# An audio tower on one Trainium2 chip: head values by fp32 column groups, drives of later heads on GpSimd, step-by-step tables, row groups in full attention

## The chip, the cores and the metric

The kernel runs on the eight cores of one Trainium2 chip, batch element b on core b, with nothing exchanged between the cores. Each core has TensorE (matrix products), VectorE, ScalarE and GpSimd, which follow instruction streams of their own and meet at semaphores, and SyncE, whose queue issues the loads and the store. The metric is the device time of the slowest core in microseconds. Tiles have 128 partitions; SBUF holds the data, and PSUM, eight banks of 512 fp32 per partition, takes the matmuls' results. GpSimd has no access to PSUM in this kernel.

## The reference, cut to what matters

The tower is a tokenizer over 367 frames followed by eight layers with residuals. Two of them are touched. The first is an attention whose heads keep a complex state, a linear recurrence over the frames (`phazor` in the names). For each of the 8 heads, k, q and v are 32 wide; the outer product of k and v drives a 32 x 32 complex state, which turns and decays in each frame, and q reads its real part:

```python
h = h + _L0_attn_ref(_layernorm(h, axis=-1), L0_attn_wq_w, ..., L0_attn_phazor, L0_attn_phazor_init,
                     L0_attn_last_conv_init)
```

The second is a plain softmax attention with 8 heads of width 16:

```python
Q = jnp.einsum('bnd,hdk->bhnk', latent, q_proj) + q_bias[None, :, None, :]
K = jnp.einsum('bnd,hdk->bhnk', latent, k_proj) + k_bias[None, :, None, :]
V = jnp.einsum('bnd,hdk->bhnk', latent, v_proj) + v_bias[None, :, None, :]
S = jnp.einsum('bhqk,bhmk->bhqm', Q, K) / D_K ** 0.5
P = jax.nn.softmax(S, axis=-1)
out = jnp.einsum('bhqm,bhmk->bhqk', P, V)
return out.transpose(0, 2, 3, 1).reshape(b, n, d) @ out_w.T
```

## The kernel before, in words

The layers are stages that run one after the other (`tokenize`, `phazor_attention`, an expert layer, a selective scan, another expert layer, `full_attention`, and three more). Within a stage each engine has a program of its own, written out by hand, whose order is fixed; an engine that waits holds up everything behind it in its program.

The complex-state stage spreads the 32 x 32 state of a head over 8 tiles of 128 lanes (four value columns j by 32 key rows in each). The 367 frames are cut into 8 spans of 46, so there are 64 steps n = (h, c). A step works like this. GpSimd's `drive` (L698) multiplies u, the product of k and v on the lanes, with a table of 46 drive factors, real and imaginary part. VectorE runs two scans over the span with the decays (L801), multiplies their result with the table of turns (L772), makes the two start terms of the next span (L807), then makes one tile of u, twelve tiles ahead (`make_u`, L765), and multiplies the finished part of the step before with q (`with_q`, L781). TensorE adds the two parts of a step with the identity (`add_parts`, L518) and, a head later, sums the tiles' rows (`sum_rows`, L532); at the end it multiplies with the output weights.

The values v reach the lanes in two moves: `fill_v_rows` and `leave_rest` (L492 to L502) leave each head's 32 rows as three bf16 parts whose sum is the fp32 value, which ScalarE copies (`copy_part`, L602), and `fill_v` (L509) spreads them by one bf16 matmul per tile with a matrix of ones (`to_lanes`). Three helper tables for that are made in the tokenizer by VectorE (L329 to L332).

The tables of turns, drives and carries are made per pair of heads (`TurnTables`): levels 1, 2, 4, 8 by GpSimd in one go ahead of an even head, the products of levels 16 and 32 and of the drives by ScalarE (`table_products`, L130 and L145), the sums by GpSimd (L123, L124, L151). For the first head GpSimd makes all of it in the tokenizer, for the second VectorE makes the turns at the start of the stage, before the first u.

`full_attention` holds q as two groups of four heads with 32 rows per head, and k as eight copies of 128 rows of which only the head's 32 are not zero. So each score product (`scores` L1567, `scores_t` L1577) contracts over all 128 rows. A unit is two heads of one chunk, two matmuls into two banks out of three pairs. Eight plain units come first, for the maxima (VectorE, L1699), then transposed and plain ones alternate, then the rest of the transposed ones, which ScalarE exponentiates (L1688).

## Time and profile before

| | us |
|---|---|
| median of three timed runs | 723.35 |
| lowest and highest of them | 722.58, 749.86 |
| profiled execution, its own time | 716.83 |
| span of its slowest core, first to last instruction | 714.7 |
| VectorE busy | 518.0 |
| TensorE busy (matmuls) | 547.9 |
| ScalarE busy | 319.1 |
| GpSimd busy | 241.4 |

The rows further down are of core 1 of the profiled execution, in microseconds from the first instruction. PE is TensorE, PEld its weight loads, DVE VectorE, ACT ScalarE and POOL GpSimd. An fp32 matmul is two instructions on TensorE. L with a number is a line of the kernel. Busy times of TensorE are modelled by the profiler, and PEclk is the granted clock as a share of 2.4 GHz.

### The profile page before, as it was taken

The numbers are of one execution on the slowest core, as the hardware profiler recorded it, in microseconds if no ns is written. First come the engines' busy times: TensorE is split into PE (matmuls) and PEld (weight loads), VectorE is DVE, ScalarE is ACT, GpSimd is POOL, SyncE is SP. The second block draws the span as 40 slices with busy tenths as digits, with TensorE's granted clock in tenths as the row PEclk, the third lists the DMA queues.
The fourth block names the chain that finished last, engine by engine and source line by source line (L and its number), as shares of the span: only waits on it lengthen the run. The fifth ranks groups of instructions, "written<-read, shape, count | busy, mean of one in ns | idle before, by whom it ended". The sixth has DMA issues, their size and how long they took to land. (4 is left out here: it accounts for less than half of the span.)

```text
span 714.7 us, 7457 instructions; the slowest of 8 cores (710.5 to 714.7 us)
## 1 busy us (share of the span) xinstructions
PE 547.9 (77%) x2298; PEld 315.2 (44%) x2298; DVE 518.0 (72%) x963; ACT 319.1 (45%) x682; POOL 241.4 (34%) x262
## 2 busy tenths in 40 slices
PE   6776777787777789894377779996999366668997
PEld 3322333343332446552133337785654211126776
DVE  6689999999999985656999993785531797703311
ACT  4356344544510000615456542540223499974542
POOL 6896684593672700201466640220400000000000
PEclk9969999999998959999599999997899855558999
DMA  5400000000000000840000000000700000000000
GB/s 122 119 2 0 0 0 1 0 1 0 0 1 0 0 0 1 232 145 1 1 0 0 1 0 1 1 1 0 238 0 1 0 1 0 1 0 1 1 1 11
DMA packets 8121, 15.89 MB, mean 22 GB/s; under 512 B 3889, under 2 KB 6674, under 8 KB 7314
## 3 DMA queue, kind: packets, MB, share of 16 engines
q1 hardware_dynamic: 8082, 15.42, 7.4%
q8 instruction: 18, 0.29, 0.2%
q14 instruction: 21, 0.17, 0.1%
HBM read 15.23 MB, written 0.19 MB: 22 GB/s over the span
## 5 line engine op out<-in xcount | busy, mean ns | idle before, releaser
L518 PE MATMUL ps<-phz_state,ident 128*128 128x368 f32 x256 | 106.4, 542 | 14.1 <-DVE phz_z L781 13.2
L698 POOL TENSOR_TENSOR phz_state<-phz_u,phz_drive 128x736 f32<-128x736 f32 x64 | 101.4, 1619 | 42.2 <-DVE phz_u L765 39.1
L801 DVE TENSOR_TENSOR_SCAN ps<-ps,phz_state 128x384 f32<-128x384 f32 x128 | 115.4, 948 | 0.1
L518 PEld LDWEIGHTS ps<-phz_state,ident 128*128 128x128 f32 x256 | 48.4, 209 | 50.5 <-issue 27.2
L1790 PE MATMUL ps<-wave_wav,wave_pick 128*32 128x367 f32 x256 | 42.8, 819 | 35.2 <-ACT wave_wav L1814 35.2
L1138 POOL TENSOR_TENSOR ssm_h<-ssm_u,ssm_b_lane 128x734 f32<-128x734 f32 x32 | 51.7, 1620 | 31.8 <-DVE ssm_hc L1204 17.6
L772 DVE TENSOR_TENSOR phz_state<-ps,phz_turn 128x736 f32<-128x736 f32 x64 | 59.2, 925 | 2.2
L1212 DVE TENSOR_TENSOR_SCAN ssm_h<-ps,ssm_h 128x734 f32<-128x734 f32 x32 | 53.7, 1679 | 1.7 <-POOL ssm_h L1138 1.3
L509 PE MATMUL ps<-phz_v_parts,phz_to_lanes 96*128 96x367 bf16 x64 | 21.2, 345 | 42.8 <-DVE phz_u L765 42.8
L1071 PE MATMUL ps<-ssm_hc,ident 128*128 128x367 f32 x128 | 47.0, 492 | 0.0
L1298 PEld LDWEIGHTS ps<-moe_w,moe_hid 128*128 128x128 f32 x384 | 45.2, 192 | 3.8 <-issue 0.5
L1900 POOL MEMSET win_mask<- 128x256 f32 x1 | 0.3, 311 | 137.5 <-issue 137.5
L532 PE MATMUL ps<-phz_z,phz_row_pick 128*128 128x367 f32 (+3 forms) x160 | 46.7, 426 | 0.0
L1298 PE MATMUL ps<-moe_w,moe_hid 128*128 128x128 f32 x384 | 45.4, 275 | 0.3 <-DVE moe_acc L1450 0.3
L1288 PE MATMUL ps<-normed,moe_w 128*128 128x367 f32 x128 | 42.6, 476 | 0.5 <-DVE normed L402 0.5
L130 ACT ACTIVATE phz_prod<-phz_turn 128x32 f32<-128x32 f32 (+1 forms) x192 | 41.8, 308 | 1.0 <-POOL phz_turn L124 0.9
L1341 ACT ACTIVATE moe_hid<-ps,moe_b 128x367 f32<-128x367 f32 x64 | 33.7, 565 | 19.1 <-PE ps L1288 18.2
L765 DVE SCALAR_TENSOR_TENSOR phz_u<-ps,phz_vb,phz_k_rep 128x367 f32<-128x367 f32 x64 | 37.3, 592 | 4.2 <-PE ps L509 4.2
L1790 PEld LDWEIGHTS ps<-wave_wav,wave_pick 128*32 128x32 f32 x256 | 9.6, 159 | 67.3 <-ACT wave_wav L1814 44.2
L509 PEld LDWEIGHTS ps<-phz_v_parts,phz_to_lanes 96*128 96x128 bf16 x64 | 6.0, 98 | 71.5 <-DVE phz_u L765 62.0
L781 DVE TENSOR_TENSOR phz_z<-ps,phz_q_rep 128x368 f32<-128x368 f32 x64 | 34.1, 533 | 3.4 <-PE ps L518 3.4
L602 ACT CAST phz_v_parts<-ps 32x367 bf16<-32x367 f32 x24 | 11.0, 458 | 53.4 <-PE ps L502 42.9
(428 smaller groups left out, 1037.8 us busy)
## 6 DMA issues: line engine op xcount, KB each, us to landing
moe_w<-in_moe_w SPq DMA_DIRECT2D x4, 2048.0 KB
moe_w<-in_moe_w SPq DMA_DIRECT2D x2, 1024.0 KB, 8.5
phz_wk<-in_wk_w SPq DMA_DIRECT2D x1, 512.0 KB, 5.5
phz_wq<-in_wq_w SPq DMA_DIRECT2D x1, 512.0 KB, 6.5
moe_gamma<-in_moe_gamma SPq DMA_DIRECT2D x1, 512.0 KB
moe_b<-in_moe_b SPq DMA_DIRECT2D x1, 512.0 KB
tok_w<-in_tok_kernel SPq DMA_DIRECT2D x1, 256.0 KB, 3.6
ssm_w_in<-in_ssm_w_in SPq DMA_DIRECT2D x1, 256.0 KB, 2.7
```

The source lines that it names most:

```text
L130: ins = self.nc.scalar.activation(self.products(c, m)[:, :, tile, :], self.turn[:, :, tile, 0:m], ACT.Copy, scale=self.turn[:, c, tile, n ...
L518: ins = nc.tensor.matmul(g.ps[:, Z_BANK, 0:TILES * SPAN].rearrange("p (a c) -> p a c", c=SPAN), g.ident[:, :], state[h % 2][:, part, c, :, ...
L532: ins = nc.tensor.matmul(g.ps[:, ACC_BANK, frames], g.row_pick[:, at:at + DIM], z[h % 2][:, t, frames], start=(first and t == 0), stop=(h ...
L698: ins = nc.gpsimd.tensor_tensor(state[h % 2][:, :, c, :, TERMS:], u[h % 2][:, :, c * SPAN:(c + 1) * SPAN].unsqueeze(1).broadcast_to(shape) ...
L772: tt(state[h % 2][:, :, c, :, TERMS:], scanned_state()[:, :, :, TERMS:], g.turn_tab[pair % TABLES][:, :, side * TILES:(side + 1) * TILES, ...
L801: nc.vector.tensor_tensor_scan(g.ps[:, STATE_BANK + part, 0:SCANNED], decays(h), mine, 0.0, ALU.mult, ALU.add).then_inc(scanned, 1)
L1071: ins = nc.tensor.matmul(g.ps[:, Y_BANKS[k], 0:FRAMES], g.ident[:, :], hc[st % RING][:, k, :], start=(st == 0), stop=(st == states - 1))
L1138: nc.gpsimd.tensor_tensor(h[st % 4][:, :, :], u[:, :, :], b_lane[st % RING][:, :].unsqueeze(1).broadcast_to([DIM, parts, FRAMES]), ALU.mul ...
L1212: nc.vector.tensor_tensor_scan(flat, d_a[st % sides], flat, 0.0, ALU.mult, ALU.add).then_inc(scanned, 1)
L1288: nc.tensor.matmul(g.ps[:, k, 0:FRAMES], w.w1[:, e, k * DIM:(k + 1) * DIM], x[:, 0:FRAMES], start=True, stop=True).then_inc(up_ready, 1)
L1298: ins = nc.tensor.matmul(out, hid[e % 2][:, k, c * DIM:(c + 1) * DIM], w.w2[:, e, k, :], start=(k == 0), stop=(k == inner - 1))
L1790: ins = nc.tensor.matmul(g.ps[group * rows:(group + 1) * rows, SUM_BANK, 0:FRAMES], g.wave_pick[:, part, n * rows:(n + 1) * rows], wav[b % ...
```

## The change

In the complex-state stage:

- v is no longer split into bf16 parts. `fill_v` makes a tile by four fp32 matmuls, each with one weight column repeated 32 times, into the four groups of 32 PSUM partitions. The rows, the parts, their copies and the helper tables are gone.
- VectorE makes u only for the tiles 0 to 15 (heads 0 and 1). For the others ScalarE copies v with its bias into a ring of four SBUF tiles (`read_v`), and GpSimd multiplies with k (`make_u` in its program), eight tiles ahead.
- `sum_rows` puts the tiles' rows in four column groups of 32 as well; the output weights are loaded by four loads with their rows reordered to suit.
- The drive table of the first head is made at the start of the stage by GpSimd. VectorE makes only the small levels of the second head's turns; the rest goes through ScalarE's products and GpSimd's sums. The tables of a later pair are made in slices between the steps, in the order that is written out below.
- The two scans of a step raise one semaphore instead of two.

In `full_attention`, k is held like q, two groups of 128 rows, and a score product contracts over its head's 32 rows, in that head's row group. The zeroing of k and the copies by head go.

```diff
@@ tokenize, GpSimd and VectorE
-            done, tables = Steps(pool, table_step), TurnTables(nc, g, 0, slice(0, TILES))
-            tables.turns(done)
-            pool.wait_ge(params_loaded, 48)
-            tables.drives(done)
-            pool.wait_ge(decays_ready, 1)
-            tables.carries()
+            TurnTables(nc, g, 0, slice(0, TILES)).turns(Steps(pool, table_step))
...
-            dve.wait_ge(g.phz_loaded, 16 * 10)
...
+            dve.wait_ge(g.phz_loaded, 16 * 12)
@@ phazor_attention, sizes
+    ON_VECTOR = 2 * TILES
+    LEAD = TILES + 2
+    LANE_RING = 4
+    COLUMNS = 4
+    JOBS = HEADS // 2
...
+    def slices_up_to(job, stage):
+        if job == 0:
+            return stage + 1
+        return 4 + 16 * (job - 1) + (0, 8, 12)[stage]
@@ TensorE
+            def fill_k(h):
+                wait_from(pe, q_read, h - 1)
...
+            def fill_q(h):
+                pe.wait_ge(k_read, min(h + 2, HEADS) if h else 1)
+                wait_from(pe, q_read, h)
...
+            def fill_v(n):
+                if n <= TILES:
+                    wait_from(pe, first_u, n - 1)
+                elif n <= ON_VECTOR:
+                    pe.wait_ge(first_u, n)
+                else:
+                    pe.wait_ge(v_read, n - ON_VECTOR)
                 h, t = divmod(n, TILES)
+                for a in range(PER_TILE):
+                    j = h * WIDTH + t * PER_TILE + a
+                    ins = nc.tensor.matmul(g.ps[a * WIDTH:(a + 1) * WIDTH, v_bank(n), 0:FRAMES],
+                                           g.wv[:, j:j + 1].broadcast_to([DIM, WIDTH]), g.normed[:, 0:FRAMES], start=True,
+                                           stop=True)
+                ins.then_inc(v_filled, 1)
...
             for n in range(steps):
                 h, c = divmod(n, SPANS)
+                if n + LEAD < LANE_TILES:
+                    fill_v(n + LEAD)
                 add_parts(n)
                 if c == 1 and h + 2 < HEADS:
                     fill_k(h + 2)
                 if c == 2 and h + 1 < HEADS:
                     fill_q(h + 1)
+                if c in (2, 4) and h:
+                    begin = (c - 2) // 2 * COLUMNS
+                    sum_rows(h - 1, by_column[begin:begin + COLUMNS])
@@ ScalarE
+            def read_v(n):
+                act.wait_ge(v_filled, n + 1)
+                wait_from(act, u_done, n - ON_VECTOR - LANE_RING + 1)
+                nc.scalar.activation(v_lane[n % LANE_RING][:, :], g.ps[:, v_bank(n), 0:FRAMES], ACT.Identity,
+                                     bias=g.vbias[:, n:n + 1]).then_inc(v_read, 1)
...
+            def products(job, stage, tiles):
+                act.wait_ge(levels_ready, 3 * (job - 1) + stage + 1)
+                if stage == 0:
+                    act.wait_ge(tables_done, job + 1 if job > 1 else 1)
...
             act.wait_ge(pads_set, 1)
             spread_decay(0)
             read_k(0)
             read_k(1)
+            second_products(0)
             read_q(0)
             spread_decay(1)
+            second_products(1)
+            second_products(2)
+            products(1, 0, range(PAIR))
+            for n in range(steps):
+                h, c = divmod(n, SPANS)
                 pair, side = divmod(h, 2)
+                if ON_VECTOR <= n + LEAD < LANE_TILES:
+                    read_v(n + LEAD)
+                if c == 0 and h and h + 1 < HEADS:
+                    spread_decay(h + 1)
+                if c == 1 and h + 2 < HEADS:
                     read_k(h + 2)
+                if c == 2 and h + 1 < HEADS:
                     read_q(h + 1)
...
+                if pair + 1 < JOBS:
+                    if not side:
+                        products(pair + 1, 1, range(2 * c, 2 * c + 2))
+                    elif c < SPANS // 2:
+                        products(pair + 1, 2, range(4 * c, 4 * c + 4))
+                if pair + 2 < JOBS and side and c >= SPANS // 2:
+                    at = 4 * (c - SPANS // 2)
+                    products(pair + 2, 0, range(at, at + 4))
@@ GpSimd
+            def make_u(n):
+                h, t = divmod(n, TILES)
+                if t == 0:
+                    pool.wait_ge(k_read, h + 1)
+                    pool.wait_ge(drive_done, (h - 1) * SPANS)
+                pool.wait_ge(v_read, n - ON_VECTOR + 1)
+                nc.gpsimd.tensor_tensor(u[h % 2][:, t, 0:FRAMES], v_lane[n % LANE_RING][:, :], k_rep[h % 2][:, :], ALU.mult
+                                        ).then_inc(u_done, 1)
...
+            def large_sums(job, stage):
+                pool.wait_ge(products_ready, slices_up_to(job, stage))
+                TurnTables(nc, g, job).level_sums(LARGE_LEVELS[stage]).then_inc(levels_ready, 1)
+            def finish(tables):
+                tables.drive_sum(0)
+                tables.drive_sum(1)
+                tables.carries().then_inc(tables_done, 1)
+            done(first.drive_products())
+            finish(first)
+            pool.wait_ge(tables_done, 1)
+            for n in range(steps):
+                h, c = divmod(n, SPANS)
                 pair, side = divmod(h, 2)
+                job = pair + 1
+                drive(h, c)
+                if h and n + TILES < LANE_TILES:
+                    make_u(n + TILES)
+                if (h, c) in ((0, 0), (0, 2)):
+                    stage = c // 2
+                    pool.wait_ge(products_ready, slices_up_to(0, stage))
+                    second.level_sums(LARGE_LEVELS[stage]).then_inc(second_levels, 1)
+                if (h, c) == (0, 1):
+                    small_levels(1, SMALL_LEVELS[:2])
+                if (h, c) == (0, 3):
+                    small_levels(1, SMALL_LEVELS[2:])
+                if (h, c) == (0, 5):
+                    pool.wait_ge(products_ready, slices_up_to(0, 2))
+                    finish(second)
+                    pool.wait_ge(tables_done, 2)
+                if job < JOBS:
+                    if not side and c == (0 if pair else SPANS - 1):
+                        large_sums(job, 0)
+                    if side and c == 0:
+                        large_sums(job, 1)
+                    if side and c == 5:
+                        pool.wait_ge(products_ready, slices_up_to(job, 2))
+                        finish(TurnTables(nc, g, job))
+                        pool.wait_ge(tables_done, job + 2)
+                if job + 1 < JOBS and side:
+                    if c == 1:
+                        small_levels(job + 1, SMALL_LEVELS[:2])
+                    if c == 2:
+                        small_levels(job + 1, SMALL_LEVELS[2:])
@@ VectorE
-                if n + LEAD < LANE_TILES:
+                if n + LEAD < ON_VECTOR:
                     make_u(n + LEAD)
@@ full_attention
-        k = s.sb("k", [DIM, heads, PADDED])
+        k = [s.sb(f"k{n}", [DIM, PADDED]) for n in range(groups)]
...
                 for i in range(2):
-                    ins = nc.tensor.matmul(g.ps[:, bank + i, 0:FRAMES], q[n][:, c * DIM:(c + 1) * DIM],
-                                           k[:, n * per + r + i, 0:FRAMES], start=True, stop=True)
+                    mine = block_of(r + i)
+                    ins = nc.tensor.matmul(g.ps[:, bank + i, 0:FRAMES], q[n][mine, c * DIM:(c + 1) * DIM], k[n][mine, 0:FRAMES],
+                                           start=True, stop=True)
...
-                for r in range(per // 2):
-                    mine = block_of(r)
-                    nc.vector.tensor_scalar(k[mine, n * per + r, :], g.ps[mine, PROJ_BANKS[n][1], 0:PADDED],
-                                            w.qk_bias[mine, 1, n:n + 1], None, ALU.add).then_inc(k_read, 1)
+                nc.vector.tensor_scalar(k[n][:, :], g.ps[:, PROJ_BANKS[n][1], 0:PADDED], w.qk_bias[:, 1, n:n + 1], None, ALU.add
+                                        ).then_inc(k_read, 1)
```

## Rows read from the trace of the kernel before

**Rows 1.** Busy time by stretch: length, PE, PEld, DVE, ACT, POOL, PEclk, DMA.

```profile
42.90:72.30 29.40, 18.78 (x46) 8.54 (x46) 29.11 (x47) 19.19 (x83) 22.46 (x18) 0.83 0.00 0
...
248.70:278.90 30.20, 27.42 (x75) 15.87 (x76) 26.54 (x41) 0.00 (x0) 0.00 (x0) 0.72 0.00 1
...
505.50:556.30 50.80, 47.64 (x209) 27.23 (x208) 18.09 (x27) 15.45 (x21) 2.45 (x1) 1.00 0.15 53
```

**Rows 2.** VectorE in order of time: start, duration, line, what, idle before.

```profile
42.92 1.81 DVE L801 TENSOR_TENSOR_SCAN ps<-ps,phz_state 128x384 f32<-128x384 f32 x2
...
53.67 1.81 DVE L801 TENSOR_TENSOR_SCAN ps<-ps,phz_state 128x384 f32<-128x384 f32 x2
...
57.41 1.80 DVE L801 TENSOR_TENSOR_SCAN ps<-ps,phz_state 128x384 f32<-128x384 f32 x2
...
239.16 1.80 DVE L801 TENSOR_TENSOR_SCAN ps<-ps,phz_state 128x384 f32<-128x384 f32 x2
...
242.38 1.80 DVE L801 TENSOR_TENSOR_SCAN ps<-ps,phz_state 128x384 f32<-128x384 f32 x2
...
278.37 0.54 DVE L781 TENSOR_TENSOR phz_z<-ps,phz_q_rep 128x368 f32<-128x368 f32 x1 [1.66 <-PE ps L518]
```

**Rows 3.** End of the tokenizer and VectorE's small levels, in order of time.

```profile
22.55 0.54 DVE L402 TENSOR_TENSOR normed<-normed,ps 128x367 f32<-128x367 f32 x1 [1.03 <-PE ps L377]
...
24.21 0.20 POOL L159 TENSOR_TENSOR phz_carry<-phz_turn,phz_neg_r 128x8 f32<-128x8 f32 x1
...
28.09 0.22 DVE L124 TENSOR_TENSOR phz_turn<-phz_state 128x64 f32<-128x64 f32 x1
```

**Rows 4.** TensorE: two lines in order of time, and the wave stage's group (busy, mean ns).

```profile
46.70 2.66 PE L518 MATMUL ps<-phz_state,ident 128*128 128x368 f32 x4
...
544.36 0.85 PE L1593 MATMUL ps<-att_probs,att_va 128*32 128x384 f32 x8
...
L1790 PE MATMUL ps<-wave_wav,wave_pick 128*32 128x367 f32 x256 | 42.8, 819 | 35.2 <-ACT wave_wav L1814 35.2
```

**Rows 5.** GpSimd in order of time.

```profile
38.10 0.97 POOL L151 TENSOR_TENSOR phz_drive<-phz_state 128x368 f32<-128x368 f32 x1
...
40.86 7.88 POOL L698 TENSOR_TENSOR phz_state<-phz_u,phz_drive 128x736 f32<-128x736 f32 x5
...
79.76 3.45 POOL L151 TENSOR_TENSOR phz_drive<-phz_prod 128x736 f32<-128x736 f32 x2 [5.43 <-ACT phz_prod L145]
...
84.00 0.24 POOL L107 COPY phz_turn<-phz_unit 128x32 f32<-128x32 f32 x1
...
90.46 1.61 POOL L698 TENSOR_TENSOR phz_state<-phz_u,phz_drive 128x736 f32<-128x736 f32 x1
...
102.58 0.74 POOL L123 TENSOR_TENSOR phz_turn<-phz_prod 128x256 f32<-128x256 f32 x1 [2.48 <-ACT phz_prod L130]
```

**Rows 6.** ScalarE's table products of one level, in order of time.

```profile
42.30 6.94 ACT L130 ACTIVATE phz_prod<-phz_turn 128x32 f32<-128x32 f32 x32
```

**Rows 7.** Two lines by themselves: duration min/median/max in ns.

```profile
L827 POOL TENSOR_TENSOR ssm_bc_rest<-ssm_bc_rest,ssm_bc_mid x1: 1048/1048/1048, 338.0 to 338.0; 96x367 f32<-96x367 f32 x1
...
L1277 POOL TENSOR_TENSOR moe_base<-moe_x_rows,moe_b x8: 993/1367/1373, 447.0 to 481.8; 128x384 f32<-128x384 f32 x8
```

**Rows 8.** TensorE's last row sums of the stage, in order of time.

```profile
278.17 3.70 PE L532 MATMUL ps<-phz_z,phz_row_pick 128*128 128x92 f32 x32
```

**Rows 9.** Full attention in order of time: plain scores, a maximum, shift of q, transposed scores.

```profile
511.30 8.90 PE L1567 MATMUL ps<-att_k,att_q 128*128 128x367 f32 x28
...
520.24 0.93 DVE L1699 TENSOR_REDUCE att_neg_max<-ps 128x2 f32<-128x734 f32 x1 [0.31 <-PE ps L1567]
521.20 0.56 DVE L1704 TENSOR_TENSOR att_q<-att_q,ps 128x384 f32<-128x384 f32 x1
...
538.02 2.85 PE L1577 MATMUL ps<-att_q,att_k 128*128 128x384 f32 x8 [0.65 <-DVE att_q L1704]
```

More of the change, by code:

```diff
@@ L37 @@
 TABLES = 3
-V_PARTS = 3
 TERMS = 2
@@ new lines, in make_u, with small_levels @@
+            def make_u(n):
[6 more added lines that the diff above has]
+                                        ).then_inc(u_done, 1)
+            def small_levels(job, levels):
+                tables = TurnTables(nc, g, job, prod=small_prod)
+                if levels[0] == SMALL_LEVELS[0]:
+                    wait_from(pool, turned, 2 * SPANS * (job - TABLES + 1))
+                    tables.begin(done)
+                for n in levels:
+                    done(tables.level_products(n))
+                    ins = tables.level_sums(n)
+                    if n == SMALL_LEVELS[-1]:
+                        ins.then_inc(levels_ready, 1)
+                        pool.wait_ge(levels_ready, 3 * (job - 1) + 1)
+                    else:
+                        done(ins)
@@ L753, in _ @@
             dve.wait_ge(pads_set, 1)
-            second = TurnTables(nc, g, 0, slice(TILES, PAIR), nc.vector, second_prod)
-            second.turns(Steps(dve, second_step))
-            second.carries().then_inc(second_turned, 1)
+            done = Steps(dve, second_step)
+            tables = TurnTables(nc, g, 0, slice(TILES, PAIR), nc.vector, second_prod)
+            tables.begin(done)
+            for n in SMALL_LEVELS:
+                done(tables.level_products(n))
+                ins = tables.level_sums(n)
+                if n != SMALL_LEVELS[-1]:
+                    done(ins)
+            ins.then_inc(second_small, 1)
             def make_u(n):
@@ L1576, in scores_t @@
                 for i in range(2):
[L1577 removed]
+                    mine = block_of(r + i)
+                    ins = nc.tensor.matmul(g.ps[:, bank + i, 0:PADDED], k[n][mine, m * DIM:(m + 1) * DIM], q[n][mine, :],
                                            start=True, stop=True)
```

267 lines of the change are left out of this document (70 added, 197 removed).

## The prediction

> **What bounds the kernel now.** The program is a row of stages on each core, with no waiting between cores, so I read busy time by stretch first [rows 1]: the reader is to see that the change touches two stages with different limits. In the 8-head stage, of which the first head's stretch is shown, VectorE is busy 29.1 of 29.4 us, TensorE 18.8, ScalarE 19.2, GpSimd 22.5. In the full-attention stretch TensorE is busy 47.6 of 50.8 us. So in the first a microsecond off VectorE counts, in the second one off TensorE.
>
> Then VectorE in order of time [rows 2]. One of the 64 steps of the recurrence lasts 57.41 - 53.67 = 3.74 us while it also makes a tile of u, and 242.38 - 239.16 = 3.22 us in the last 12 steps, which make none. The first scan starts at 42.92 and the last product with q ends at 278.37 + 0.54 = 278.91: 236.0 us, of which 52 x 3.74 + 12 x 3.22 = 233.1 are steps and 2.9 are late stalls. Nothing that GpSimd, ScalarE or TensorE do in between is waited for; all of them have slack now, and the question is whether they keep it.
>
> **The 8-head stage: what is removed.** VectorE makes u only for tiles 0 to 15: ten ahead of the loop (before: twelve), six in steps 0 to 5. So 46 steps fall from 3.74 to 3.22: 46 x 0.52 = -23.9 us.
>
> **Its beginning.** GpSimd now makes no drive table in the tokenizer, whose last instruction was its carry product, ending at 24.41, while the normalized input was ready at 23.09 [rows 3]; with half a microsecond to the next stage it starts at about 23.6 instead of 24.7. The three table copies that VectorE loses there, and the two more loads on SP's queue, lie ahead of waits that end later; I cost them at nothing. VectorE makes only the four small levels of the second tables ahead of u: these ended at 28.31, 3.6 us after the stage's start [rows 3]. Tiles of v are now four fp32 matmuls into four column groups. The nearest row is attention's product with the probabilities: eight instructions (four matmuls) in 0.85 us [rows 4], about 0.8 in a row. At that price the first u starts at 27.3, tiles 2 to 7 follow at TensorE's 0.8, and q's matmul and two tiles without a second bank (1.4 us each) bring the tenth u to about 36.3. That is the first scan, 6.6 us earlier. The other bound is the wave stage at the lower clock level (1.2 GHz): 42.8 us for 128 matmuls, 1.34 us per four [rows 4], which gives 41.3. I take 36.3, because TensorE has little idle time here.
>
> **A new wait in head 0.** This is the largest cost. TensorE's fill_q(1) stands in step 2 and waits for k_read 3, thus ScalarE's read_k(2). ScalarE's loop has products(1, 1, ...) ahead of that, at step (0,0), and this waits for levels_ready 2, which GpSimd gives by large_sums(1, 0) behind its drive (0,7). Counted from GpSimd's first drive, at 33.4 (eight u done), GpSimd has: eight drives at 7.88/5 = 1.58 plus one small copy, 12.8; four small levels, 90.46 - 84.00 = 6.5; the second table's two levels of sums, 1.8 (half the width of the 0.74 us sums), its drive sums 2 x 0.97 and four carries (the 0.7 between the drive sums' end at 83.2 and the copy at 84.00), 2.6; large_sums(1, 0), 2 x 0.70 = 1.4 [rows 5]. Together 25.1, so 58.5. ScalarE adds four products at 6.94/32 = 0.22 [rows 6] and the read, 1.5; TensorE, idle until then, does q and the v tile at the lower level, 2.6: tile 13 is there at 62.7. VectorE wants it in step 3, at 36.3 + 3 x 3.74 + 2.7 - 0.5 = 49.8. Behind its make_u(13) its whole loop is queued. So VectorE stands for 13 us (11 to 14, the lower end with TensorE at its upper level).
>
> **GpSimd in the odd heads.** A step of GpSimd is a drive, 1.58, and from head 1 a u. For a 367-wide product on GpSimd the rows give 0.97 (368 wide) [rows 5], 1.05 for a 367-wide line, and 1.37 for 384 in the expert stage [rows 7]; I take 0.95, by the width and as the first of them stands in this stage; below, half of the 736-wide drive, 0.8, is the bound. So 2.53 against VectorE's 3.22: alone that is no bound. But heads 1 and 3 carry the tables too: large_sums 1.4, small levels 6.5, drive sums and carries 3.45 + 0.7 = 4.2. And GpSimd can't run far ahead, since u of tile n+8 waits for ScalarE's read, TensorE's v and VectorE's turn of two steps before, and large_sums(job, 1) waits for ScalarE's last slice of the step before: I find 0.6 us of lead left behind it. Then steps 1 and 2 need 2 x 2.53 + 6.5 = 11.6 of GpSimd where VectorE takes 6.4: it stands 4.6. Two steps win back 1.4, and the drive sums cost 4.2 - 0.7 - 1.4 = 2.1 more. That is 6.7 per head, twice; head 5 has no small levels, four steps ahead of its sums give 2.8 + 0.6 of lead, and 0.1 is left. Heads 2 and 4 lose 0.3 each at their first large_sums. Sum 14 us; 8 more with u at 1.37, 2 less with u at 0.8.
>
> The Trainium skill speaks against this move: "GPSIMD Engine Reference", section 3, has VectorE about twice as fast in elementwise work of two inputs, 4497 ns against 2293 at 2048 elements. The rows agree (0.97 on GpSimd, 0.52 on VectorE). An estimate by width from that page, 0.81 us, would make the sum 2 us lower.
>
> **The end.** The last row sums are 32 instructions in 3.70 us, most behind the last product with q [rows 8]. In column groups they overlap by four, as [rows 4] show: about 1.0, of which 2.0 is gained on the path.
>
> The stage: 6.6 earlier; loop -23.9 + 13 + 14 = +3.1, less 1.5 of late stalls that lighter row sums spare; end -2.0. Together -7.0 us.
>
> **Full attention.** Scores become K = 32 products in two row groups and two banks. Two matmuls take 8.90/7 = 1.24 us of TensorE now (28 instructions are seven pairs) [rows 9]. The trace has no row groups; the bounds are no overlap, 1.24, and one matmul's time, 0.62; I take 0.78, by the column groups of [rows 4]. The eight maxima then go at VectorE's 0.93 plus a gap, 0.95 instead of 1.24; the first scores start 0.4 earlier, since k is one copy per group; the shift of q, ended at 521.76, ends at 518.7. From there each transposed and plain pair takes 1.6 instead of 2.5: the seventh transposed pair starts at about 530.0 instead of 538.02, with the maxima's turn and second shift between. The last six pairs save 6 x 0.46 = 2.8. Sum -10.8; -0.5 at no overlap, -13 at full. ScalarE, busy 15.5 of 50.8 us there [rows 1], keeps up with its exponentials. The zeroing of k on GpSimd was waited for by nothing.
>
> "TensorE: Matmul & The Clock Gate", part 3, of the Trainium skill lets matmuls in different row groups start some 4 ns apart, so that two cost little more than one; by it the gain would be the 13. No row here shows it.
>
> **Sum.** The profiled execution took 716.83 us. 716.8 - 7.0 - 10.8 = 699.0, 2.5% less; the median of the timed runs, 723.35, is 6.5 above that execution, and times the same ratio it gives 705.4. I forecast 705, its own range 697 to 713 (u at 1.37 us, late first scan, or pairs at 0.62).
>
> **Rivals.**
> The waits don't bind: GpSimd's tables run beside the drives or ScalarE gets to k earlier. For it: GpSimd is idle for 7 of 29.4 us in head 0 now [rows 1]; against it: the queue orders above are fixed. Without head 0's 13 us: 692. Chance 0.10.
>
> Row groups don't overlap: attention gives 0.5 instead of 10.8. For it: no row shows two row groups at work. Against: column groups overlap. 716. Chance 0.15.
>
> GpSimd's u costs 1.37 as in [rows 7] and the first scan comes at 41 as well: +13: 718. Chance 0.10.
>
> Slower: TensorE falls to its lower level in heads 1 to 6. The granted clock was 0.83 in head 0 and 0.72 in head 7 [rows 1]. At 1.2 GHz a step needs 2.66 for the two parts [rows 4], 1.34 for the tile of v, and 0.65 for a share of k, q and row sums: 4.6 against VectorE's 3.22, about 1.2 more than with the stalls above. Over half of 56 steps that is +34, so 739; it decides from 18 / 1.2 = 15 such steps, where the whole gain is gone. Against it: at 2.4 GHz a step needs half of that, 2.3 of 3.22, a larger share than the 18.8 of 29.4 of head 0 now, and a slow TensorE would be busy all the time. Chance 0.07.
>
> The forecast keeps 0.58.
>
> **How the numbers follow.** About 2% (14 us) is what a measurement of this kernel can tell from no change, so faster means under 709. Forecast: three quarters of 0.58 lie there, and all of the first rival: 0.53. Within 2%: the rest of the forecast and two rivals, 0.40. Slower: 0.07. The range leaves out the slow rival and the far half of the first: 690 to 722.
>
> **What would show it.** Right: the first scan near 36; VectorE idle for 11 to 14 us ahead of its fourteenth u; GpSimd's u near 0.95 us; VectorE waiting for drives in steps 2, 3 and 6 of heads 1 and 3, 6 to 7 us per head; steps of 3.22 elsewhere; attention's transposed pairs near 0.8 and its end 11 us closer to its start. Wrong: a loop without the gap in head 0, drives late in every step, TensorE's clock near 0.5 in heads 1 to 6, or score pairs still at 1.24.

## The result: 1.1% slower where 2.5% faster was forecast

| us | before | after |
|---|---|---|
| median of four runs each | 723.19 | 730.74 |
| lowest | 722.58 | 726.67 |
| span of core 1 in the profiled execution | 714.7 | 717.2 |

The ratio of after to before is 1.0106, with a 95% interval of 1.0073 to 1.0139: slower, by 7.6 us of 720, and no change by the mark of 2%. In every run of the changed kernel four or five of the eight cores had a mean granted clock of TensorE of 0.80 to 0.84 and took 721 to 732 us, while the others took 714 to 721 at 0.85 or 0.86; the rows below are of core 1, one of the latter, on which the kernel lost only 2.5 us.

The two halves of the change went apart. On core 1 the residual sum of the 8-head stage starts 15.0 us later. Before, and after:

```profile
283.96 0.60 DVE L817 SCALAR_TENSOR_TENSOR hidden<-ps,phz_ob,hidden 128x367 f32<-128x367 f32 x1 [5.06 <-PE ps L590]
```

```profile
298.92 0.60 DVE L802 SCALAR_TENSOR_TENSOR hidden<-ps,phz_ob,hidden 128x367 f32<-128x367 f32 x1 [2.70 <-PE ps L540]
```

From there the stages between run as before on this core (211.7 us to the residual sum ahead of full attention, 212.0 before), and full attention takes 47.6 us instead of 59.8. First VectorE in order of time (start, duration, line, idle before), from the normalized input to the first scan, to be laid beside [rows 2, 3]:

```profile
23.65 0.54 DVE L389 TENSOR_TENSOR normed<-normed,ps 128x367 f32<-128x367 f32 x1 [1.87 <-PE ps L364]
...
27.10 0.18 DVE L123 TENSOR_TENSOR phz_turn<-phz_state 128x32 f32<-128x32 f32 x1
27.32 2.82 DVE L114 TENSOR_TENSOR phz_state<-phz_turn 128x128 f32<-128x128 f32 x2
30.17 0.93 DVE L122 TENSOR_TENSOR phz_turn<-phz_state 128x64 f32<-128x64 f32 x1
31.03 0.99 DVE L123 TENSOR_TENSOR phz_turn<-phz_state 128x64 f32<-128x64 f32 x1
...
36.55 0.60 DVE L750 SCALAR_TENSOR_TENSOR phz_u<-ps,phz_vb,phz_k_rep 128x367 f32<-128x367 f32 x1 [0.62 <-PE ps L475]
...
43.14 0.96 DVE L785 TENSOR_TENSOR_SCAN ps<-ps,phz_state 128x384 f32<-128x384 f32 x1
```

and GpSimd beside it:

```profile
27.12 2.87 POOL L135 TENSOR_TENSOR phz_prod<-phz_turn,phz_init 128x736 f32<-128x736 f32 x2 [7.66 <-remote]
30.07 1.87 POOL L150 TENSOR_TENSOR phz_drive<-phz_prod 128x368 f32<-128x368 f32 x2
```

VectorE's last small level ended 0.22 after 28.09 in [rows 3]; here it ends at 32.0. Its two products take 2.82 us together while GpSimd makes its own two in 2.87, and its two sums 0.93 and 0.99 while GpSimd makes its two in 1.87. The level before, ahead of GpSimd's start, went at its usual 0.18. TensorE, which waits for u, idles 4.83 us meanwhile, and in the next 6 us its granted clock is 0.53, close to the lower of its two levels (1.2 GHz is 0.50). Its next tiles of v, and its window from 32 to 38 us (PEclk is the third column from the end):

```profile
32.59 6.67 PE L475 MATMUL ps<-normed,phz_wv 128*32 128x367 f32 x48 [4.83 <-DVE phz_u L750]
...
32.00:38.00 6.00, 5.41 (x40) 1.60 (x40) 3.06 (x7) 3.50 (x16) 0.58 (x4) 0.53 0.18 74
```

From the loop, VectorE's groups between 34 and 305 us (busy, mean ns, idle before and what ended it):

```profile
L785 DVE TENSOR_TENSOR_SCAN ps<-ps,phz_state 128x384 f32<-128x384 f32 x128 | 115.5, 948 | 22.7 <-POOL phz_state L645 22.7
L767 DVE TENSOR_TENSOR phz_z<-ps,phz_q_rep 128x368 f32<-128x368 f32 x64 | 34.2, 534 | 4.6 <-PE ps L485 4.1
L750 DVE SCALAR_TENSOR_TENSOR phz_u<-ps,phz_vb,phz_k_rep 128x367 f32<-128x367 f32 x14 | 8.4, 599 | 19.5 <-PE ps L475 19.4
```

Of the 19.5 us, 5.3 lie ahead of the first scan. The other 14.2 are head 0's wait (0.95, 1.88, 9.75 and 1.61 us ahead of the twelfth to the fifteenth u; the forecast had all of it ahead of the fourteenth). The forecast's chain is there, link by link:

```profile
64.25 0.74 POOL L123 TENSOR_TENSOR phz_turn<-phz_prod 128x256 f32<-128x256 f32 x1
...
65.03 0.94 ACT L129 ACTIVATE phz_prod<-phz_turn 128x28 f32<-128x28 f32 x4 [3.51 <-POOL phz_turn L123]
65.88 0.55 ACT L552 ACTIVATE phz_k_rep<-ps,phz_kb 128x367 f32<-128x367 f32 x1
...
66.47 1.59 PE L461 MATMUL ps<-normed,phz_wq 128*128 128x367 f32 x2 [7.87 <-ACT phz_k_rep L552]
68.00 1.45 PE L475 MATMUL ps<-normed,phz_wv 128*32 128x367 f32 x8
...
69.51 0.60 DVE L750 SCALAR_TENSOR_TENSOR phz_u<-ps,phz_vb,phz_k_rep 128x367 f32<-128x367 f32 x1 [9.75 <-PE ps L475]
```

The 22.7 us ahead of scans are late drives: 7.3, 2.5, 7.1, 1.5 and 4.3 us in heads 1 to 5. Head 5 has no small levels to make; GpSimd and then VectorE there:

```profile
210.31 0.67 POOL L122 TENSOR_TENSOR phz_turn<-phz_prod 128x224 f32<-128x224 f32 x1 [2.86 <-ACT phz_prod L129]
...
222.00 0.98 POOL L661 TENSOR_TENSOR phz_u<-phz_v_lane,phz_k_rep 128x367 f32<-128x367 f32 x1 [1.32 <-ACT phz_v_lane L565]
...
227.33 3.46 POOL L150 TENSOR_TENSOR phz_drive<-phz_prod 128x736 f32<-128x736 f32 x2 [1.12 <-ACT phz_prod L144]
...
233.26 1.81 DVE L785 TENSOR_TENSOR_SCAN ps<-ps,phz_state 128x384 f32<-128x384 f32 x2 [3.82 <-POOL phz_state L645]
```

GpSimd is not short of time in this head; it stands waiting for ScalarE three ways, and has no lead left when its drive sums come.

Full attention, from the residual sum ahead of it to its own. Before:

```profile
495.97 0.54 DVE L1479 TENSOR_TENSOR hidden<-hidden,ps 128x367 f32<-128x367 f32 x1 [3.38 <-PE ps L1330]
...
555.75 0.54 DVE L1739 TENSOR_TENSOR hidden<-hidden,ps 128x367 f32<-128x367 f32 x1 [0.98 <-PE ps L1659]
```

After, with two units of transposed scores (two pairs of matmuls), and the stretch to lay beside the last of [rows 1]:

```profile
510.63 0.54 DVE L1464 TENSOR_TENSOR hidden<-hidden,ps 128x367 f32<-128x367 f32 x1 [3.38 <-PE ps L1315]
...
545.92 1.02 PE L1563 MATMUL ps<-att_q,att_k 32*128 32x384 f32 x8 [0.65 <-DVE att_q L1683]
...
558.26 0.54 DVE L1715 TENSOR_TENSOR hidden<-hidden,ps 128x367 f32<-128x367 f32 x1 [0.98 <-PE ps L1645]
```

```profile
519.20:558.80 39.60, 36.40 (x211) 18.48 (x212) 16.32 (x25) 12.49 (x17) 0.52 (x1) 0.83 0.21 70
```

### The profile page after: what moved, and what is told of

Same layout as the page of the kernel before. It is cut to its first block and busy times, and to the rows that moved or that the text cites. A ratio compares the mean times of both kernels' runs of the same rounds, so it can differ in the third digit from the quotient of the medians.

```text
span 724.9 us, 8323 instructions; the slowest of 8 cores (715.4 to 724.9 us)
## 1 busy us (share of the span) xinstructions
PE 548.0 (76%) x2682; PEld 290.7 (40%) x2682; DVE 493.0 (68%) x898; ACT 341.0 (47%) x750; POOL 281.9 (39%) x315
## 5 line engine op out<-in xcount | busy, mean ns | idle before, releaser
L485 PE MATMUL ps<-phz_state,ident 128*128 128x368 f32 x256 | 111.1, 562 | 64.6 <-DVE phz_z L767 62.6
L785 DVE TENSOR_TENSOR_SCAN ps<-ps,phz_state 128x384 f32<-128x384 f32 x128 | 115.5, 948 | 23.4 <-POOL phz_state L645 23.3
L645 POOL TENSOR_TENSOR phz_state<-phz_u,phz_drive 128x736 f32<-128x736 f32 x64 | 103.2, 1617 | 23.4 <-DVE phz_u L750 21.9
L475 PE MATMUL ps<-normed,phz_wv 128*32 128x367 f32 x512 | 57.7, 535 | 9.0 <-DVE phz_u L750 6.3
L1056 PE MATMUL ps<-ssm_hc,ident 128*128 128x367 f32 x128 | 54.9, 562 | 0.0
L565 ACT ACTIVATE phz_v_lane<-ps,phz_vb 128x367 f32<-128x367 f32 x48 | 27.0, 562 | 58.7 <-PE ps L475 58.7
L661 POOL TENSOR_TENSOR phz_u<-phz_v_lane,phz_k_rep 128x367 f32<-128x367 f32 x48 | 46.5, 968 | 11.9 <-ACT phz_v_lane L565 11.9
L129 ACT ACTIVATE phz_prod<-phz_turn 128x32 f32<-128x32 f32 (+1 forms) x192 | 43.4, 308 | 13.0 <-POOL phz_carry L158 7.7
L1326 ACT ACTIVATE moe_hid<-ps,moe_b 128x367 f32<-128x367 f32 x64 | 33.6, 564 | 19.9 <-PE ps L1273 19.1
L334 PE MATMUL ps<-centre,ident 128*128 128x128 f32 x196 | 33.7, 315 | 0.0
L334 PEld LDWEIGHTS ps<-centre,ident 128*128 128x128 f32 x196 | 31.5, 228 | 5.4 <-issue 4.3
## 6 DMA issues: line engine op xcount, KB each, us to landing
tok_w<-in_tok_kernel SPq DMA_DIRECT2D x1, 256.0 KB, 3.5
ssm_w_in<-in_ssm_w_in SPq DMA_DIRECT2D x1, 256.0 KB, 2.6
```

Source lines behind the costliest of these rows:

```text
L334: nc.tensor.matmul(g.ps[:, SPARE_BANK, 0:DIM], g.ident[:, :], g.centre[:, :], start=True, stop=True)
L475: ins = nc.tensor.matmul(g.ps[a * WIDTH:(a + 1) * WIDTH, v_bank(n), 0:FRAMES], g.wv[:, j:j + 1].broadcast_to([DIM, WIDTH]), g.normed[:, 0: ...
L485: ins = nc.tensor.matmul(g.ps[:, Z_BANK, 0:TILES * SPAN].rearrange("p (a c) -> p a c", c=SPAN), g.ident[:, :], state[h % 2][:, part, c, :, ...
L645: ins = nc.gpsimd.tensor_tensor(state[h % 2][:, :, c, :, TERMS:], u[h % 2][:, :, c * SPAN:(c + 1) * SPAN].unsqueeze(1).broadcast_to(shape) ...
L785: ins = nc.vector.tensor_tensor_scan(g.ps[:, STATE_BANK + part, 0:SCANNED], decays(h), mine, 0.0, ALU.mult, ALU.add)
L1056: ins = nc.tensor.matmul(g.ps[:, Y_BANKS[k], 0:FRAMES], g.ident[:, :], hc[st % RING][:, k, :], start=(st == 0), stop=(st == states - 1))
```

## The experiments

All ratios are to the kernel before, run on the same chip in the same rounds; the changed kernel's is 1.011. A ratio holds the whole kernel, the stages that no edit touches too, and those differ between chips and cores by their clock (the end of the next section says by how much). So the table adds the length of the 8-head stage alone, from the end of the normalized input to the start of the residual sum, in the profiled execution: the median of its eight cores, and their range.

| kernel | ratio | 8-head stage, us |
|---|---|---|
| before | 1 | 259.2 (256.4 to 261.0) |
| changed | 1.0106 | 274.7 (273.9 to 277.3) |
| before, attention changed | 0.9829 | 259.7 (256.0 to 260.9) |
| changed, k of head 2 early | 0.9931 | 265.5 (259.0 to 268.3) |
| changed, nothing side by side at the start | 1.0001 | 271.9 (270.3 to 274.6) |
| changed, small levels in even heads | 1.0033 | 274.6 (271.7 to 278.6) |
| changed, v two steps earlier | 1.0060 | 278.9 (274.2 to 281.3) |
| changed, small levels and v | 1.0028 | 274.2 (273.5 to 276.0) |
| changed, small levels, v and slices | 0.9879 | 267.1 (265.6 to 267.9) |
| changed, slices alone | 0.9945 | 267.5 (265.4 to 269.4) |
| changed, all u on VectorE | 1.0273 | 288.2 (286.4 to 292.1) |
| changed, four edits | 0.9825 | 259.6 (257.1 to 263.2) |
| changed, five edits | 0.9691 | 251.5 (248.9 to 253.1) |
| five edits, head 0's slices later | 0.9730 | 252.6 (250.1 to 255.6) |

The idle time of VectorE in the loop is stated for one core, with the range of the cores where it is wide.

**The halves apart.** The kernel before with only full attention changed.

```diff
-        k = s.sb("k", [DIM, heads, PADDED])
+        k = [s.sb(f"k{n}", [DIM, PADDED]) for n in range(groups)]
...
```

> The kernel before with the change of full attention alone; the 8-head stage stays as it was. Theory A (the two halves of the change are independent; attention gained what its stretch shows, 59.7 to 47.7 us, and all that was lost, was lost in the 8-head stage): 12 us less than before, about 711, ratio 0.983 to 0.985, the attention stretch 47 to 48 us. Rival (matmuls in row groups pull TensorE's granted clock down, and later stages give the gain back): the stretch as short, but 716 to 723 in all, and a mean granted clock under 0.87 against 0.88 before.

Measured 0.9829 (0.9799 to 0.9858), 12.3 us; the stretch takes 47.9 us. Theory A holds. The mean granted clock was 0.86 to 0.875, a little lower, as the rival says, but it took nothing back. So the 8-head stage holds the whole loss.

**Head 0's wait.**

```diff
             second_products(2)
+            read_k(2)
             products(1, 0, range(PAIR))
...
-                if c == 1 and h + 2 < HEADS:
+                if c == 1 and 0 < h < HEADS - 2:
                     read_k(h + 2)
```

> The changed kernel, but ScalarE reads k of head 2 ahead of its products for the next tables instead of behind the first slices of the second level. Theory A (the wait of TensorE's q for that read, and with it VectorE's wait of 9.8 us ahead of one u in head 0, comes from ScalarE's queue order alone): VectorE's idle time ahead of u in the loop falls from 15.1 to about 4 us, the stage is 10 to 12 us shorter, 719 to 721 in all. Rival B (GpSimd's tables are the real bound; GpSimd stands idle 14.4 us at the end of head 0 now, and what VectorE wins there it loses to late drives in head 1): VectorE's idle time ahead of scans rises from 22.7 to 30 or more, and the whole is at most 4 us shorter, 727 to 731.

Measured 0.9931 (0.9906 to 0.9955), 1.75% or 12.6 us below the changed kernel by the ratios; the stage is 9.2 us shorter. VectorE's idle time ahead of u in the loop of core 4 is 2.2 us (0.8 to 3.3 by core); of the 6.6 in its row, 4.4 lie ahead of the first scan:

```profile
L751 DVE SCALAR_TENSOR_TENSOR phz_u<-ps,phz_vb,phz_k_rep 128x367 f32<-128x367 f32 x14 | 8.4, 598 | 6.6 <-PE ps L475 6.5
```

The idle time ahead of scans is 23.6. One read's place in ScalarE's queue was nearly all of the wait, and nothing of it came back in head 1 (7.1 to 7.4 us of late drives there): theory A.

**Work side by side at the start.**

```diff
+            pool.wait_ge(second_small, 1)
             done(first.drive_products())
             finish(first)
```

> The changed kernel, but GpSimd begins the first head's drive table only when VectorE has finished its small levels. Theory A (VectorE's level 8 took 4.6 us instead of 1 since both engines worked on SBUF side by side, and nothing else holds the first u): the four small levels end about 3.5 us after the stage's start instead of 7.2, the first scan comes 3 us earlier (at about 40 on an undisturbed core), 727 to 728 in all. Rival C (TensorE at its lower clock level paces the first u, 1.22 us apart, and the first scan waits for the tenth tile whatever VectorE did earlier): first scan at most 1 us earlier, 730. If GpSimd's drives come too late by the wait, the first scan waits for a drive.

Measured 1.0001 (0.9987 to 1.0015), 7.6 us below the changed kernel by the ratios; the stage is 2.8 us shorter. VectorE, then GpSimd, on core 2, and TensorE's tiles of v and its window (PEclk 1.00):

```profile
24.81 0.49 DVE L114 TENSOR_TENSOR phz_state<-phz_turn 128x128 f32<-128x128 f32 x2
25.34 0.23 DVE L122 TENSOR_TENSOR phz_turn<-phz_state 128x64 f32<-128x64 f32 x1
...
34.68 1.81 DVE L786 TENSOR_TENSOR_SCAN ps<-ps,phz_state 128x384 f32<-128x384 f32 x2
```

```profile
25.78 2.80 POOL L135 TENSOR_TENSOR phz_prod<-phz_turn,phz_init 128x736 f32<-128x736 f32 x2 [7.68 <-DVE phz_turn L123]
```

```profile
26.26 4.54 PE L475 MATMUL ps<-normed,phz_wv 128*32 128x367 f32 x48 [1.01 <-DVE phz_u L751]
...
28.00:34.00 6.00, 5.09 (x50) 1.08 (x42) 3.37 (x6) 2.17 (x8) 5.51 (x11) 1.00 0.44 157
```

The same two products of VectorE take 0.49 us alone and 2.82 beside GpSimd's. The loads are not the cause: the DMA engines were busy all the time in both stretches (share 0.99 from 27.3 to 32.05 us there, 1.01 from 24.8 to 25.7 here). From the normalized input to the end of the small levels it is 4.0 us instead of 7.8, and from the first u to the first scan 9.1 instead of 11.2 (10.4 to 11.2 by core), since TensorE now waits 1.0 us instead of 4.8 and stays at full clock. So the first scan comes 6.0 us earlier, twice what theory A gave: theory A had one part, and rival C, the slow clock, was the other, as its consequence. GpSimd's drives came in time. About 3 of the 6 us are lost again later in the stage: by the median of the cores the waits ahead of scans rose from 23.2 to 25.0, and those for products with q from 4.4 to 5.5. Head 0's wait is 15.7 us on cores 1 and 2 and 13.8 to 14.3 on the others.

**Late drives: which end holds GpSimd back.** Five kernels. First, small levels moved into the heads before:

```diff
-                if job + 1 < JOBS and side:
-                    if c == 1:
-                        small_levels(job + 1, SMALL_LEVELS[:2])
...
+                if (h, c) == (0, SPANS - 1):
+                    small_levels(2, SMALL_LEVELS)
+                if h == 2 and c >= SPANS - 4:
+                    small_levels(3, SMALL_LEVELS[c - SPANS + 4:c - SPANS + 5])
```

> The changed kernel, with GpSimd's four small levels of the third and fourth pair's tables moved out of the odd heads 1 and 3: to the end of head 0 (where GpSimd is idle for 14.4 us) and one by one into steps 4 to 7 of head 2. Theory A (GpSimd has more work in an odd head, about 33 us, than VectorE, 26): idle time of VectorE ahead of scans falls from 22.7 to 10 to 13 us, hardly any left in head 1, some 3 more in head 2; 719 to 722 in all. Rival D (drives are late since u waits for the chain of v by TensorE and ScalarE, which runs in VectorE's step order, so that GpSimd's lead is short whatever its tables cost): at most 3 us of it goes, 728 to 730.

Measured 1.0033 (1.0012 to 1.0054), between the two theories, but the stage is no shorter, and 20.3 us are left ahead of scans (20.3 to 23.4 by core): rival D. The waits of the small levels went (7.3 to 4.3 us in head 1), but the drive sums alone now cost 3.8 us in each odd head.

Second, v earlier, which is what rival D asks for:

```diff
-    LANE_RING = 4
+    LANE_RING = 6
+    EXTRA = 2
...
-                if n + LEAD < LANE_TILES:
-                    fill_v(n + LEAD)
+                for m in v_tiles(n):
+                    fill_v(m)
```

> The changed kernel, with the tiles of v for GpSimd made two steps earlier (twelve tiles ahead instead of ten, from step 6 on, two in steps 6 and 7) and a ring of six tiles instead of four. Theory A2 (what GpSimd could save in the even heads is lost, since v of tile n+10 is made in step n's place of TensorE's order: its lead ends at about two steps, and every burst of table work comes out in VectorE's wait): VectorE's idle time ahead of scans falls from 22.7 to 12 to 15 us, the waits at steps 2 to 4 of head 3 and step 7 of head 5 most, hardly any of head 1's; ratio to the kernel before 0.998 to 1.002 where the changed kernel has 1.011. Rival E (the lead is cut by ScalarE's slices of products: GpSimd's second sums wait 2.9 us for the last slice of an odd head's first step, its drive sums 1.1): at most 3 us of the 22.7 go, ratio 1.006 to 1.010.

Measured 1.0060 (1.0023 to 1.0097), not to be told from the changed kernel, with 23.4 us ahead of scans (22.2 to 26.7 by core): theory A2 falls, and the idle time and the ratio are rival E's. The stage is 4.2 us longer, which neither said; head 1 alone lost 8.4 to 9.3 us to late drives instead of 7.3 to 7.7.

Third, both together:

> The two edits together: small levels moved into the even heads, and v two steps earlier with a ring of six. With the small levels moved alone, VectorE's idle time ahead of scans was still 20.2 us, with 3.8 each at the drive sums of heads 1, 3 and 5. Theory A2 (GpSimd's short lead): 4 to 8 us are left of it, ratio to the kernel before 0.987 to 0.994. Rival E (ScalarE's slices set when GpSimd goes on): 16 us or more are left, ratio 1.000 to 1.004.

Measured 1.0028 (1.0002 to 1.0055), 22.0 us ahead of scans. Rival E again, and GpSimd's own groups (80 to 270 us) show why. The changed kernel on core 0:

```profile
L661 POOL TENSOR_TENSOR phz_u<-phz_v_lane,phz_k_rep 128x367 f32<-128x367 f32 x48 | 46.3, 966 | 12.0 <-ACT phz_v_lane L565 12.0
L150 POOL TENSOR_TENSOR phz_drive<-phz_prod 128x736 f32<-128x736 f32 x6 | 10.4, 1749 | 1.3 <-ACT phz_prod L144 1.1
...
L122 POOL TENSOR_TENSOR phz_turn<-phz_prod 128x224 f32<-128x224 f32 (+1 forms) x5 | 3.5, 704 | 14.0 <-ACT phz_prod L129 14.0
```

and this one:

```profile
L674 POOL TENSOR_TENSOR phz_u<-phz_v_lane,phz_k_rep 128x367 f32<-128x367 f32 x48 | 46.3, 964 | 1.7 <-ACT phz_v_lane L575 1.7
L150 POOL TENSOR_TENSOR phz_drive<-phz_prod 128x736 f32<-128x736 f32 x6 | 10.4, 1751 | 11.1 <-ACT phz_prod L144 11.1
L122 POOL TENSOR_TENSOR phz_turn<-phz_prod 128x224 f32<-128x224 f32 (+1 forms) x5 | 3.5, 705 | 17.8 <-ACT phz_prod L129 17.8
```

GpSimd no longer waits for v (12.0 to 1.7 us); it waits for ScalarE's products instead (15.1 to 28.9). ScalarE reads a tile of v in each step and so keeps VectorE's pace, and its products stand one slice per step behind these reads: the last slice comes with VectorE's step, however early GpSimd is. Fourth, then, the slices pushed together, on this kernel and on the changed one alone. GpSimd's drive sums stand one step earlier as well:

```diff
-                    if not side:
-                        products(pair + 1, 1, range(2 * c, 2 * c + 2))
-                    elif c < SPANS // 2:
-                        products(pair + 1, 2, range(4 * c, 4 * c + 4))
+                    if not side and c < 4:
+                        products(pair + 1, 1, range(4 * c, 4 * c + 4))
+                    if side and c < 2:
+                        products(pair + 1, 2, range(8 * c, 8 * c + 8))
...
-                    if side and c == 5:
+                    if side and c == 4:
```

> Small levels in even heads and v two steps earlier, as run before (ratio 1.003, 22 us of VectorE's idle time ahead of scans), and ScalarE's table products pushed together: the second level's in steps 0 to 3 of an even head instead of 0 to 7, the drives' in steps 0 and 1 of an odd head instead of 0 to 3, the next pair's first level in steps 5 and 6 instead of 4 to 7; GpSimd's drive sums one step earlier. Theory E (GpSimd's sums wait for the last of these slices, 5.1 and 3.2 us in head 5, and so its lead is given away before each burst): of the 22 us ahead of scans 5 to 10 are left, ratio 0.978 to 0.989. Rival G (the lead ends elsewhere, at the chain of v or at GpSimd's own work): 17 us or more are left, ratio 0.998 to 1.004.

> The changed kernel with the push of ScalarE's slices alone (small levels where they were, v ten tiles ahead, a ring of four). Theory H (GpSimd's lead needs both ends, early slices and early v: with either alone the other takes it away): idle time ahead of scans stays between 18 and 23 us, ratio 1.004 to 1.010. Theory E by itself (the slices are what ends the lead, the longer ring is worth nothing): 12 to 16 us, ratio 0.995 to 1.002, the small levels in heads 1 and 3 being what is left.

With the two other edits 0.9879 (0.9830 to 0.9929) and 12.1 us ahead of scans, 10 less than without; alone 0.9945 (0.9907 to 0.9983) and 15.0 (15.0 to 15.8 by core). So theory E, by itself: small levels and ring add 0.7% to it by the ratios, with intervals that overlap, and 0.4 us by the stage; theory H falls for the total. The first kernel is in theory E's ratio, though not in its 5 to 10 us. By heads the losses in the kernel with slices alone are 5.2, 0.5, 5.3, 0.0 and 4.0 us (core 5), so in head 5 the slices did almost nothing (4.3 before). GpSimd waits there for v, which ScalarE now copies behind its longer slices; with v earlier as well it is 2.7, so in that head both ends are needed, as theory H says. What the earlier drive sums alone are worth was not separated from the slices. In the second kernel (core 5) GpSimd's sums wait 2.8 us and its drive sums not at all:

```profile
L150 POOL TENSOR_TENSOR phz_drive<-phz_prod 128x736 f32<-128x736 f32 x6 | 10.3, 1744 | 0.0
...
L122 POOL TENSOR_TENSOR phz_turn<-phz_prod 128x224 f32<-128x224 f32 (+1 forms) x5 | 3.5, 704 | 2.8 <-ACT phz_prod L129 2.8
```

**Was u right on GpSimd?** The changed kernel with all u on VectorE.

```diff
-    ON_VECTOR = 2 * TILES
+    ON_VECTOR = LANE_TILES
...
-                if h and n + TILES < LANE_TILES:
-                    make_u(n + TILES)
```

> The changed kernel with u of all heads on VectorE again, straight from PSUM; no copies of v by ScalarE, no u on GpSimd. Theory A (moving u took 48 x 0.52 = 25 us off VectorE and GpSimd gave 22 of them back as late drives): VectorE's idle time ahead of scans falls from 22.7 to under 3 us, its steps are 3.74 again, and the time is the same within 3 us, ratio 1.007 to 1.016. Rival (the late drives come from the tables alone, without u): idle time ahead of scans stays over 10 and the ratio goes to 1.025 or more; or (GpSimd's u slows VectorE through their SBUF accesses beyond the waits): steps under 3.74 and a ratio under 1.003.

Measured 1.0273 (1.0201 to 1.0344), 12 us longer, and the stage is 13.5 us longer. The waits ahead of scans go to 1.4 us, as theory A says, so the late drives did come with u on GpSimd. But the time is not theory A's; it is in the range of the first rival, without that rival's reason. VectorE now waits more for TensorE's four-matmul tiles:

```profile
L782 DVE TENSOR_TENSOR_SCAN ps<-ps,phz_state 128x384 f32<-128x384 f32 x128 | 115.5, 948 | 1.4 <-POOL phz_state L643 1.3
L747 DVE SCALAR_TENSOR_TENSOR phz_u<-ps,phz_vb,phz_k_rep 128x367 f32<-128x367 f32 x60 | 35.7, 595 | 30.4 <-PE ps L475 30.4
```

In the loop of core 1 it adds up: 48 x 0.52 = 25.0, -21.3 ahead of scans, +12.6 ahead of u (26.8 of the 30.4 us lie in the loop, where the changed kernel has 14.2), -1.8 ahead of the products with q (2.8 instead of 4.6): 14.5 us, and the loop took 14.1 longer (267.2 beside 253.1). With v in tiles of four matmuls, the move of u is a gain even in the changed kernel.

**Put together.** The edits for k, for the start, for small levels and for v in one kernel:

> All four edits on the changed kernel: k of head 2 read early, GpSimd's first drive table behind VectorE's small levels, small levels in even heads, v two steps earlier. If they add (k early -12, no work side by side -7.5, drives' waits by theory A2 -15): ratio to the kernel before 0.960 to 0.967, below the kernel with the attention alone (0.983). By rival E for the drives' waits: 0.977 to 0.985. If TensorE, which now has less time per step, becomes late instead: idle time ahead of the products with q over 10 us (4 to 5 in the changed kernel).

Measured 0.9825 (0.9769 to 0.9881), with 22 us ahead of scans: the waits by rival E. With the slices too:

> The same edit of ScalarE's slices on the kernel with the four edits (ratio 0.983 to the kernel before). Theory E: another 12 to 17 us less, ratio 0.958 to 0.967, below the kernel with the change of attention alone (0.983). Rival G: no more than 5 us less, 0.975 to 0.983. If what VectorE wins is given back by a lower granted clock of TensorE: ratio 0.970 or more though the idle time ahead of scans is under 10 us.

Measured 0.9691 (0.9631 to 0.9751), a median of 702.6 us beside 722.5: below both kernels and below the attention change alone. The stage is 8.1 us shorter than with four edits: more than rival G allows, less than theory E's 12 to 17. On core 1, 12.4 us are left ahead of scans, and a new wait has come ahead of the products with q (10.6 us, 4.6 in the changed kernel; 6.4 to 12.9 by core); 3.8 of it is TensorE's tile of v, kept by ScalarE's longer slices:

```profile
64.61 0.55 ACT L575 ACTIVATE phz_v_lane<-ps,phz_vb 128x367 f32<-128x367 f32 x1
...
65.22 0.82 PE L485 MATMUL ps<-normed,phz_wv 128*32 128x367 f32 x8 [4.12 <-ACT phz_v_lane L575]
...
68.44 0.54 DVE L781 TENSOR_TENSOR phz_z<-ps,phz_q_rep 128x368 f32<-128x368 f32 x1 [3.81 <-PE ps L495]
```

On core 0 the same step waits 0.3 us for the product. One more kernel moves head 0's slices behind the first copies of v:

```diff
-                    if not side and c < 4:
+                    late = 0 if h else 4
+                    if not side and late <= c < late + 4:
...
```

> The kernel with all five edits (ratio 0.969 to the kernel before), but in head 0 ScalarE's slices of the second level stand in steps 4 to 7 again and not in 0 to 3, so that its first copies of v come before half of them. In that kernel VectorE waited 3.8 us for a product's parts at step 0 of head 1, and TensorE 4.1 us for the first copy of v, which ScalarE made behind 6.9 us of slices. Theory (that queue order is the whole of this wait): idle time ahead of the products with q falls from 10.6 to 6 or 7 us, 3 to 4 us less in all, ratio 0.961 to 0.967. Rival (the later slices make GpSimd's second sums late, and the wait comes back ahead of a scan in head 1): the same time within 1 us.

Measured 0.9730 (0.9679 to 0.9782), the same within the intervals, and the stage is 1.1 us longer. On core 1 the wait ahead of q went to 6.8 us as expected (6.6 to 10.9 by core), and that ahead of scans rose from 12.4 to 15.5, with a new wait of 3.3 at step 1 of head 1: the rival. The same slices are wanted early by GpSimd and late by TensorE.

## Why the prediction was wrong

| term, us | forecast | core 1 |
|---|---|---|
| normalized input to first scan (19.8 before) | 13.2 | 19.0 |
| head 0's wait | 13 | 14.2 |
| late drives | 14 | 22.7 |
| waits for products with q | 1.4 | 4.1 |
| last q to residual sum (5.1 before) | -2.0 | -2.4 |
| GpSimd's u, one | 0.95 | 0.97 |
| full attention | -10.8 | -12.1 |

**Its beginning** failed. The step took VectorE's small levels at the 3.6 us of [rows 3], where GpSimd had finished its tables, and moved GpSimd's drive table beside them without asking what the two do to each other. That is 5.8 us: 3.8 in the levels and 2 in the clock, which was low after TensorE's wait. Without the overlap the stretch took 13.0, so the rest of the step, with the price of a tile of v from [rows 4], was right. The stage does start half a microsecond behind the normalized input, as forecast. That input ends 1.1 us later on core 1 (24.19), but in all kernels here it ends at 21.5 to 25.2 us by core, so this is no effect of the change.

The Trainium skill has this rule, and the prediction did not weigh it: "SBUF — State Buffer", section "Who interferes with whom", calls the ports that the two engines share an exclusive lock, and says that a VectorE instruction with two inputs in SBUF contends with a GpSimd instruction that reads SBUF. The trace agrees, as far as VectorE goes: its two products took 2.82 us beside GpSimd's 2.87, and its two sums 1.92 beside 1.87. GpSimd's own products were hardly longer (2.87 us beside, 2.80 alone).

**GpSimd in the odd heads** failed in one sentence, "four steps ahead of its sums give 2.8 + 0.6 of lead". I counted GpSimd's own time and gave it the slack of light steps as a lead. But ScalarE makes both inputs that GpSimd needs, the last slice for its sums and v for its u, and its queue keeps VectorE's pace, so slack is idle time: head 5 lost 4.3 us instead of 0.1, heads 2 and 4 lost 2.5 and 1.5 instead of 0.3. With the slices pushed together heads 2 and 4 went to 0.5 and 0.0, and head 5 to 4.0, or to 2.7 with v earlier too. Heads 1 and 3, where I had left no lead, came out at 7.3 and 7.1 for 6.7.

**Late stalls**: the 1.5 us to be spared by lighter row sums did not come, and the waits for products with q grew to 4.1. The beginning's 5.8, the late drives' 8.7, 2.7 here, head 0's 1.2, the late input's 1.1 and the end's -0.4 make 19.1 of the 22.0 us by which the stage missed on core 1. Most of the rest was no term of the sum: VectorE waits in 30 of the 64 steps instead of 6, and a step with a wait lasts about 0.1 us more than its 3.22 (3.74 with a u) and the wait together, some 2.4 us in all.

**Right**: head 0's chain and its size, though 9.75 us of it and not 11 to 14 stand ahead of the fourteenth u; the price of u on GpSimd; the end; attention. The row groups did better than my bound: two pairs took 1.02 us, 0.51 a pair where I had set 0.62 as the least; I had counted two row groups, but neighbouring transposed units lie in the other two. (1.24 us is the distance from one maximum to the next; 8.90/7 is 1.27. Nothing hangs on it.) It did not bring the whole 13 us, as plain units go at VectorE's maximum, and the granted clock of the stretch fell from 1.00 to 0.83. The slower rival did not happen: the granted clock was 0.94 from 150 to 240 us, as in the kernel before, and low only in head 0 (0.68), where TensorE waited, and in head 7 (0.71; 0.72 before).

**The median.** Core 1 lost 2.5 us, the median 7.5. I scaled the profiled execution by the ratio of before. The other 5 us came on cores at a lower clock, and in stages that the change does not touch: on cores 4 to 7 the 8-head stage took as long as elsewhere (273.9 to 274.9 us), but from its residual sum to the one ahead of full attention it was 220 us instead of 211.7, on core 4 at a granted clock of 0.83 instead of 0.93. Two cores of the kernel with all five edits had the same 220 us (and 702 us in all, beside 692). Why the clock is low there stays open.

## What to carry to other kernels

An engine's slack is a lead only if every input of its next burst can come ahead too; list what each burst waits for, and in which engine's step order that is made. When work of GpSimd moves beside VectorE, look at whether both read two operands from SBUF at that time, and at what TensorE waits for meanwhile. A read that releases another engine belongs ahead of bulk work in a queue: here one such read was worth 9 to 12 us. And read an edit in its stage as well as in the ratio: two edits that the ratios put at 7.6 and 5.2 us shortened their stage by 2.8 us and by nothing.

## What was not expected of the hardware

The length of the blocking: VectorE's instructions of 0.23 to 0.25 us took 0.9 to 1.5 us each, about as long as GpSimd's beside them. And the second loss behind it: after 4.8 us of waiting TensorE had a granted clock of 0.53 for the next 6 us, and the same tiles of v took 6.67 us instead of 4.54.
